# Gate rows of a mixture-of-experts layer: two spread by TensorE, or all sixteen loaded from DRAM

## The diff under test

Nothing is spread by TensorE any more: `g_rows`, `g_rows_copy` and their semaphores go, and all 16 rows are loaded from DRAM. The loads ahead of the last two weight loads hold rows 0, 1, 2 to 3 and 4 to 7, where there had been 2 to 3 and 4 to 7. The first down-product waits for ScalarE's copy of the turned rows, which shares its PSUM bank.

```diff
-PE_SPREAD = 2
-G_LOADS = ((PE_SPREAD, 4), (4, 8), (8, 12), (12, 16))
-G_BANK, SPREAD_BANK = 5, (6, 5)
+G_LOADS = ((0, 1), (1, 2), (2, 4), (4, 8), (8, 12), (12, 16))
+G_BANK = 5
...
-            for n in range(2):
+            for n in range(4):
                 g_load(n)
             f_load(8)
             f_load(9)
-            g_load(2)
-            g_load(3)
+            g_load(4)
+            g_load(5)
...
-            def g_rows(e):
-
-                if SPREAD_BANK[e] == G_BANK:
-                    pe.wait_ge(gT_out, 1)
-                for t in range(OWN):
-                    mm = pe.matmul(bank[:, SPREAD_BANK[e], t * P:(t + 1) * P],
-                                   r_root[:, t, e:e + 1].broadcast_to([P, P]), ident, start=True, stop=True)
-                mm.then_inc(g_rows_full, 1)
...
             def down(j):
                 if j == 0:
 
-                    pe.wait_ge(g_rows_out, PE_SPREAD)
+                    pe.wait_ge(gT_out, 1)
...
             g_turn()
-            for e in range(PE_SPREAD):
-                g_rows(e)
             up(EARLY + 3)
...
-            def g_rows_copy(e):
-                act.wait_ge(g_rows_full, e + 1)
-                a.activation(g_of(e), bank[:, SPREAD_BANK[e], :], ACT.Copy).then_inc(g_rows_out, 1)
...
                 if j == 2:
                     g_out()
-                    g_rows_copy(0)
                 square(j)
-                if j == 2:
-                    g_rows_copy(1)
...
-                if e < PE_SPREAD:
-                    dve.wait_ge(g_rows_out, e + 1)
```

More of the change, by code:

```diff
@@ L191, in layer_kernel @@
         gT_full, gT_out, g_saved = sem("gT_full"), sem("gT_out"), sem("g_saved")
-        g_rows_full, g_rows_out = sem("g_rows_full"), sem("g_rows_out")
         g_spread = [sem(f"g_spread{k}") for k in range(len(G_LOADS))]
```

## The program it belongs to

```python
def _router(x2, gate_w, bias_e):          # sigmoid scores, best groups, best 4 of 16
    ...
    return (topk_idx, topk_w)
combine = jnp.zeros((T, N_EXPERTS)).at[rows, topk_idx].add(topk_w)
def body(acc, inp):
    wu, wd, cw = inp
    y = relu2(x2 @ wu.T) @ wd.T           # relu2(x) = square(relu(x))
    return (acc + cw[:, None] * y, None)
routed, _ = jax.lax.scan(body, jnp.zeros_like(x2), (up_w, down_w, combine.T))
shared = relu2(x2 @ shared_up.T) @ shared_down.T
out = routed + shared
```

## Baseline

| | before |
|---|---|
| time, median of 3 runs (lowest to highest) | 112.37 us (112.01 to 112.61) |
| profiled execution: its time / its span | 111.34 / 109.5 us |
| spans of the 8 cores | 108.4 to 109.5 us |
| busy: TensorE matmul, VectorE, ScalarE, GpSimd | 94%, 71%, 46%, 34% |
| chain that ended last: TensorE, VectorE, DMA | 79%, 9%, 5% |
| mean of one `weigh` first step, second step (L996, L1000) | 688, 699 ns |
| mean of one `y_low` (L1007) | 682 ns |

### One profiled run, no edit

The page is one execution under the profiler, slowest core; times in us unless marked ns, Lnnn a source line. Parts: engine busy times, 40 slices in busy tenths (PEclk is TensorE's granted clock), DMA queues, the critical chain, the costliest instruction groups (busy, mean ns, idle before and its releaser), DMA issues.

```text
span 109.5 us, 1725 instructions; the slowest of 8 cores (108.4 to 109.5 us)
## 1 busy us (share of the span) xinstructions
PE 102.4 (94%) x594; PEld 88.6 (81%) x594; DVE 77.9 (71%) x205; ACT 50.9 (46%) x107; POOL 36.7 (34%) x35
## 2 busy tenths in 40 slices
PE   6985999999999999999999999999999999999980
PEld 6973789879997898799988788888888888888850
DVE  0289998896945799952687258899997777777331
ACT  4036529669473405257792957446544422222100
POOL 0003480479793800008100084567575400000000
PEclk9999999999999999999999999999999999999998
DMA  2999998001516400000320069999337000000005
GB/s 76 181 311 193 273 375 305 30 0 15 177 21 193 178 0 0 0 0 0 85 106 6 12 118 145 337 296 334 120 93 290 0 0 0 0 6 0 0 0 191
DMA packets 4072, 12.24 MB, mean 112 GB/s; under 512 B 592, under 2 KB 848, under 8 KB 3680
## 3 DMA queue, kind: packets, MB, share of 16 engines
q1 hardware_dynamic: 3920, 12.06, 37.8%
q10 hardware_dynamic: 144, 0.07, 0.2%
HBM read 11.57 MB, written 0.56 MB: 111 GB/s over the span
## 4 chain that ended last, share of the span: by engine, by line
PE 79%; DVE 9%; DMA 5%; ACT 2%; issue 1%; SPq 0%
PE bank L498 26%; PE bank L536 24%; PE bank L377 7%; PE bank L305 5%; DMA x_tok<-x 5%; PE bank L334 3%; PE bank L424 2%; PE bank L487 2%; DVE root L801 2%; PE bank L461 1%; PE bank L295 1%; DVE x_tok L1088 1%; PE bank L369 1%; PE bank L448 1%; PE bank L390 1%
## 5 line engine op out<-in xcount | busy, mean ns | idle before, releaser
L1101 POOL TENSOR_TENSOR w_lo<-raw_f,w_hi 128x512 fp32r<-128x512 f32 x20 | 25.7, 1291 | 34.1 <-ACT w_hi L639 34.1
L670 ACT ACTIVATE xT_hi<-bank 128x512 fp32r<-128x512 f32 x20 | 12.0, 599 | 22.4 <-DVE bank L1000 22.2
L1007 DVE TENSOR_TENSOR xT_lo<-bank,xT_hi 128x512 fp32r<-128x512 f32 x20 | 13.6, 682 | 3.9 <-ACT xT_hi L670 3.8
L498 PE MATMUL bank<-f_hi,w_hi 128*128 128x512 f32 (+1 forms) x48 | 13.6, 364 | 0.2 <-ACT f_hi L650 0.2
L498 PE MATMUL bank<-f_lo,w_hi 128*128 128x512 f32 (+1 forms) x48 | 13.3, 358 | 0.0
L498 PE MATMUL bank<-f_hi,w_lo 128*128 128x512 f32 (+1 forms) x48 | 13.1, 354 | 0.0
L536 PE MATMUL bank<-xT_hi,w_hi 128*128 128x512 f32 x40 | 12.6, 392 | 0.0
L536 PE MATMUL bank<-xT_lo,w_hi 128*128 128x512 f32 x40 | 12.5, 389 | 0.0
L536 PE MATMUL bank<-xT_hi,w_lo 128*128 128x512 f32 x40 | 12.5, 389 | 0.0
L639 ACT ACTIVATE w_hi<-raw_f 128x512 fp32r<-128x512 f32 x20 | 12.3, 624 | 0.0
L1000 DVE SCALAR_TENSOR_TENSOR bank<-bank,e_chan 128x512 f32<-128x512 f32 x16 | 11.2, 699 | 0.5
(11 more groups left out here) (142 smaller groups left out, 164.2 us busy)
## 6 DMA issues: line engine op xcount, KB each, us to landing
raw_f<-weights SPq DMA_DIRECT2D x10, 512.0 KB, 6.8
e_tok<-g_dram SPq DMA_DIRECT2D x2, 1024.0 KB, 7.8
x_tok<-x SPq DMA_DIRECT2D x4, 256.0 KB, 5.4
xn<-g_dram SPq DMA_DIRECT2D x1, 1024.0 KB, 7.9
xn<-g_dram SPq DMA_DIRECT2D x1, 512.0 KB, 7.1
out<-x_tok SPq DMA_DIRECT2D x2, 256.0 KB, 2.1
row_c<-rows SPq DMA_DIRECT2D x1, 392.0 KB, 8.9
raw_k<-weights SPq DMA_DIRECT2D x1, 256.0 KB, 5.6
```

Of the source, the lines that this page charges most:

```text
L498: mm = pe.matmul(bank[:, HID_BANKS[j % len(HID_BANKS)], tokens], w[:, at:at + P], a[:, k, tokens], start=n == 0, stop=n == 3 * KC - 1)
L670: a.activation(y_hi[:, j % HB, :], y, ACT.Copy).then_inc(y_hi_done, 1)
L1007: v.tensor_tensor(y_lo[:, j % HB, :], bank[:, Y_BANKS[j % YR], :], y_hi[:, j % HB, :].bitcast(F32), ALU.subtract).then_inc(y_lo_done, 1)
L1101: g.tensor_tensor(w_lo[:, f_columns(j)], f_raw(j), w_hi[:, f_columns(j)].bitcast(F32), ALU.subtract).then_inc(f_w_lo, 1)
```

## Expected

TensorE was taken to bound the kernel; removing 1.83 us of matmuls would give near 110.5 us without a new wait, but waiting for loaded rows eats the saving (-0.4 to +0.2 us): 112.3 us, range 111.2 to 113.8.

## Timing with the edit

Run time went up by 1.8%.

The changed kernel took 114.62 us (median; 113.9 to 116.45) against 112.42 us, a ratio of 1.0179 with a 95% interval of 1.0121 to 1.0237: slower by about 2.2 us, where 112.3 us was forecast, and above the stated range.

What follows compares the result with a forecast made beforehand.

Steps and rivals of the forecast that it cites:

- TensorE bounds this stretch, and what it loses is not made up: From the turn of the gate weights to the end, waits run on TensorE alone, 1.36 us per six matmuls.
- The removed matmuls are worth 1.83 us: Sixteen spreading matmuls leave TensorE's chain; without a new wait chunk 8's up-product starts at 66.46, not 68.29 us.
- Row 0 lands 4.5 us after its issue: Load before expert 0's weighing: estimated middle value, landing at 66.1 us, up-product of chunk 8 at about 67.6.
- Row 1 is the tighter one: Row 1 lands at 68.1 to 68.7 us; expert 0's low part, ready 70.2 to 70.8, is needed at 70.56.
- The forecast's slow ending: If loads share the queue, row 1 lands near 70, down-product stands until 72, about 113.8 us; slower by over 0.5%: 0.32.
- Rows 2 to 7 have more slack: Later rows after row 1: VectorE needs 2.07 us an expert, TensorE 2.72, so they are less tight.
- The clock, a term put at nothing: TensorE's granted clock behind the wait: the prediction named no clock change and gave it no time.

## Review

### Why the prediction was wrong

The change is slower because the up-product of chunk 8 waits for gate row 0, which TensorE used to spread and which now lands 5.6 us after its load is issued on the slowest core. TensorE stands 2.71 us for it, more than the removed matmuls saved, and then runs at half the clock for a while. On that core, against the slowest one before: the turn of the gate weights ends 0.18 us later (59.54 against 59.36); from there to where the up-product could have started it is 6.83 us in place of 8.93, 2.10 us saved; the wait costs 2.71; and the first two groups behind it take 2.90 and 1.51 us in place of 1.36 each, 1.69 more. 0.18 - 2.10 + 2.71 + 1.69 = 2.48 us, which is what the end of TensorE's chain moved (108.21 against 105.73). The medians moved by 2.2 us. The wait, less what the change saved, thus puts the up-product back by 0.79 us (69.08 against 68.29); the rest was lost behind it, most of it to the clock. The chain before, between the turn and that up-product:

```profile
61.20 1.40 PE bank L498 x6
62.59 5.70 PE bank L536 x24
```

- **TensorE bounds this stretch, and what it loses is not made up: held.** Groups of six matmuls take 1.36 us before and after, and the 2.48 us lost by 73.5 us are there at the end.
- **The removed matmuls are worth 1.83 us: right, a little low.** 2.10 us came free on the slowest core, since the four down-products behind the spreading had also waited 0.40 us for ScalarE's copy of row 1 and took 5.70 us, in place of 5.44. On the cores that hardly wait the saving stays: spans of 106.6 to 107.4 us, where in the profiled execution before none was under 108.4.
- **Row 0 lands 4.5 us after its issue: the step that failed.** It was put midway between 2.1 us, for stores into an idle queue, and 7.1 us, for twice the bytes in company, as if one number held for all cores. It is two: 3.3 to 4.1 us on four cores, 5.7 to 5.8 (to the start of the weighing) on the other four, and the time is that of the slowest. The up-product, put at 67.6 us, started at 69.08: of the 1.48 us, 1.11 are the landing, 0.17 a later issue, and 0.20 the way from landing to up-product (1.70 us, put at 1.5). The traces of the kernel before held the warning: its first load of rows took from 4.7 to 7.2 us, according to the core, and the prediction read one core.
- **Row 1 is the tighter one: fell.** In the profiled execution expert 1 was weighed directly behind expert 0 on every core, with no wait for its row, and the down-product that needs the low part of expert 0 did not stand. The times put on this path were about right: on the slowest core that low part, put at 70.2 to 70.8 us, was ready at 70.84. But the up-product ahead had been held until 69.08, so it was needed later than was thought. The forecast's slow ending (a wait for row 1, 113.8 us) came near the measured time by luck, since the wait was in another place.
- **Rows 2 to 7 have more slack: held, but not by much.** No core's TensorE stood for them in the changed kernel; once nothing waited for rows 0 and 1, five cores stood for row 2.
- **The clock, a term put at nothing: failed too.** After a wait of 2.71 us the granted clock fell to 0.50. Of the 1.69 us lost behind the wait, 0.27 were lost at full clock too (core 2, which stood 2.80 us, took 1.63 and 1.36 us for the two groups), and 1.42 go with the clock, over half as much as the wait. With ten matmuls put into the wait, row 0 was just as late, no clock fell there, and the group behind the wait took 1.61 us in place of 2.90. That kernel stood at 1.0126 times the kernel before, against 1.0179 and 1.0316 in the two measurements of the change itself; the intervals overlap, so the size is read from the traces. The Trainium skill (TensorE: Matmul & The Clock Gate, part 1) says that the gate passes all or half of the pulses of a 2.4 GHz clock according to how busy the array has been; the trace agrees with 1.00 and 0.50. But a wait of this size did not bring it every time: cores 1 and 2 stood 2.79 and 2.80 us in the same execution and went on at full clock, and the one of these without another disturbance ended at 109.8 us, 2.2 us before core 4, the slowest, of which 0.9 is an earlier issue of its loads.

That row 0 is the cause was tested from the other side: with row 0 alone spread by TensorE again and row 1 loaded, the loads landed as late as ever (5.4 to 6.2 us on four cores), TensorE stood 0.5 us at most, and the kernel took 0.9959 times the time before (0.9906 to 1.0011). With the wait for rows 0 and 1 taken away by using other numbers for them, TensorE no longer stood there, but on five cores it stood 0.8 to 2.2 us for row 2: row 2 is late on those cores too, and the two rows that TensorE spread had hidden it.

What makes the row late is settled only in part. In the four profiles of kernels whose first four row loads are as in the change, the core of a pair that issued later, each by its own clock, was the slower one in 16 of 16 pairs, once by only 5.8 against 5.1 us; in the kernel before, whose first load holds two rows, in 3 of 4. With the loads of rows 2 to 7 held back, no core's row 0 took over 4.6 us: so what is in flight matters. With those loads cut to an eighth but not held back, it still took 6.0 us on one core: so the bytes behind it are not all. The Trainium skill (HBM Reference, specifications) says that the two cores of a pair share one domain's bandwidth, so that they should be measured together; what the trace shows is no even share: from 62 to 66 us of its own clock one of a pair moved 269 to 337 GB/s and the other 51 to 107. No run loads on one core of a pair alone, so that the neighbour causes the delay is inferred from the order; and whether the memory or the path to it would be what they contend for, no run here tells.

### What to carry to other kernels

A load that moves onto the critical path has to be priced by its slowest core: read its time from issue to landing on all of them, not on the one that the page shows. Work on an engine that looks like waste may be covering the latency of a load; before it is removed, ask which consumer now needs the loaded data first, and move only the part whose data is needed late (here row 1, not row 0; that took the slowdown away, but its gain of half a per cent cannot be told from none). A wait on TensorE can cost more than its length, since the granted clock may fall behind it.

### What had not been expected of the hardware

- Two neighbours that load the same amount at nearly the same time do not share evenly: in the profiled execution the first 256 KB were in use 3.3 to 4.1 us after the issue on the core of a pair that issued earlier by its own clock, 5.7 to 5.8 us on the other.
- The granted clock fell to half behind waits of 2.71 and 2.84 us on two cores, and did not behind 2.79 and 2.80 us on two others of the same execution. With rows 2 to 7 loaded to 16 partitions it fell on a core that had stood 1.97 us, and not on one that had stood 2.41.
